# Last routing pass: normed rows move to ScalarE, and the next rows are transposed ahead of the present ranks

## The chip, the cores and the metric

One NeuronCore of one Trainium2 chip runs the whole program. The metric is the device time of one launch in microseconds (us). A program runs on five engines that each have their own queue: TensorE (PE, with its weight loads listed apart as PEld), VectorE (DVE), ScalarE (ACT), GpSimd (POOL) and SyncE (SP, which here only issues DMAs). An engine takes its instructions strictly in the order in which they were written; engines wait for one another on semaphores.

## What is computed

The reference is a two-layer graph network on 6250 nodes of 256 features. Layer 0 adds a graph convolution, a linear attention block and a top-1 expert layer; layer 1 adds a second graph convolution, four linear attention blocks and a top-2 mixture of six experts. The part that the change touches is the start of that last mixture. Cut to what matters, with `x` of shape (6250, 256):

```python
x  = x + gnn(xn) + mix(xn)                       # gnn: deg_isqrt * agg @ weight
z  = (x - mean) / sqrt(var + 1e-5)               # layernorm over 256 features
rh = relu(z @ router_w1 + router_b1)             # 256 -> 128
p  = softmax(rh @ router_w2 + router_b2)         # 6 experts
top_w, top_i = top_k(p, 2);  w = softmax(top_w)  # two experts and their shares for each row
out = x + sum over the two of  w * expert(z)     # experts run after this pass
```

## The kernel before

The 6250 rows are 50 tiles of 125 rows (125 SBUF partitions). The pass that the change edits ("C1" in the code) takes four tiles at a time: 13 groups, numbered 0 to 12, the last with two tiles only. Each of its engines runs a Python loop `for j in range(-2, NP): body_c1(j)` that is unrolled into straight code, so "body j" names one stretch of each engine's queue. The work of three groups is interleaved in a body:

- On TensorE (L2800 to L2845), in this order: `hT` of group j+2 (32 transposing matmuls that sum two sources, L2808), `gnn` of group j+2 (16 matmuls, helper line L2379), `rank` of group j (10 matmuls that count, for each row and expert, the rows before it, L2822, L2824, L2826), `zT` of group j+1 (8 transposes of the normed rows, helper line L2370), `rh` of group j+1 (8 matmuls, L2836), `logit` of group j+1 (8 small matmuls, L2843).
- On ScalarE (L1271 to L1291): the copy of `hT` (j+2) out of PSUM; `pexp` (j), the exponential of the softmax on 24 numbers a row; `gexp` (j), the exponential for the two shares on 4 numbers a row; the copy of `zT` (j+1); the ReLU of `rh` (j+1). All go through one helper, so every row of ScalarE has line L1115.
- On VectorE (L2174 to L2257): `x3`, `stats`, `mean` of group j+1 (the new x and its mean and variance), then `logit`, `lmax`, `lsub` of j, then the inverse square root of j+1 in 13 short steps (L2209 and L1330 to L1336), then `lsum` to `pair` and `gdif` of j (L2213 to L2229), then `row` and `z` of j+1 (L2233, and L2237: four instructions that write `(x - mean) * rstd` into the row buffer ZR), then `gsum` to `acc` of j (L2242 to L2255), which wait for `gexp` and for `rank`. The name `made` sends a step and makes VectorE wait for its own result before the next.
- On GpSimd (L1081 to L1088): for each tile of group j two indirect DMAs that scatter the rows of ZR to the experts' lists in memory, after VectorE's `index` of j. ZR has three buffers, used in turn.
- On SyncE: after `hT` of a group the load of the next group's rows, two expert weights, and the store of an earlier group's x3. After the pass it stores six pads behind the experts' lists (L948), waits for those and for all scatters, and then loads the first expert tile (L961).

`pair` (which row chose which experts) is what `rank` waits for on TensorE; `z` is what `zT` waits for. In the code before, TensorE takes them in this order:

```python
wait(pe, c1_dve.done("pair", j));   rank ...
wait(pe, c1_dve.done("z", j + 1));  zT ...
wait(pe, c1_act.done("zT", j + 1)); rh ...
```

The pass follows four attention layers and precedes the expert stage, which cannot start until the pass, the scatters and the pads are done.

Of the kernel before, what the change touches and what calls it, by code (L numbers as in the profile page):

```python
# [28 lines left out]
T = 125  # L29
# [68 lines left out]
def named(now, *names):  # L98

    return [(x, now) for x in names]  # L100
# [10 lines left out]

C1_PE = named(2, "hT", "gnn") + named(0, "rank") + named(1, "zT", "rh", "logit")
C1_ACT = named(2, "hT") + named(0, "pexp", "gexp") + named(1, "zT", "rh")
C1_DVE = (named(1, "x3", "stats", "mean") + named(0, "logit", "lmax", "lsub") + named(1, *RSQRT)
          + named(0, "lsum", "lrec", "p", "max", "arg", "argf", "one", "pair", "gdif") + named(1, "row", "z")
          + named(0, "gsum", "g1", "g2", "at", "prod", "pos", "index", "add", "acc"))
# [208 lines left out]
def build(nc, a, out):  # L325
    ctx = ExitStack()
    with ctx:
# [175 lines left out]
        LG4, MX4, IX4, STAT4, MV4 = (x[:, :, :, :].rearrange("p s t e -> p (s t) e") for x in (LG, MX, IX, STAT, MV))  # L503
        LM4, GD4, GA4, RV4, RY4, RT4 = (four(x) for x in (LM, GD, GA, RV, RY, RT))
        pad_at = carve(NEXP1, 1)
        pad_rows = carve(NEXP1, 1).bitcast(I32)
# [471 lines left out]
        def _(pool):  # L978
# [101 lines left out]

            for j in range(NP):  # L1081
                wait(pool, c1_dve.done("index", j))
                hold(pool)
                for n in range(2 * len_of(j)):
                    for k in range(2):
                        nc.gpsimd.indirect_dma_start(
                            out=zs_d, out_offset=bass.IndirectOffsetOnAxis(ap=POS[:, 4 * j + n, k:k + 1], axis=0),
                            in_=ZR[j % ZN][:, n, :], in_offset=None).then_inc(z_scattered[j % ZN], 16)  # L1088
# [24 lines left out]
        def _(act):  # L1113
# [157 lines left out]
            def body_c1(j):  # L1271
# [5 lines left out]
                if 0 <= j:  # L1277
                    n = 2 * len_of(j)
                    wait(act, c1_dve.done("lsub", j))
                    move(LG4[:, 0:n, 0:NEXP1], LG4[:, 0:n, 0:NEXP1], ACT.Exp).then_inc(*c1_act.add("pexp", j))  # L1280
                    wait(act, c1_dve.done("gdif", j))
                    move(GD4[:, 0:n], GD4[:, 0:n], ACT.Exp).then_inc(*c1_act.add("gexp", j))
                if 0 <= j + 1 < NP:
                    wait(act, c1_pe.done("zT", j + 1))
                    for s in (slots_of(j + 1)):
                        ins = move(QF[s], pfeat(PA[s]))
                    ins.then_inc(*c1_act.add("zT", j + 1))
                    wait(act, c1_pe.done("rh", j + 1))
                    for s in (slots_of(j + 1)):
                        ins = move(HT[:, s, 0, :], PC[s][:, 0:CH], ACT.Relu, bias=col("rh_b", 0))  # L1290
                    ins.then_inc(*c1_act.add("rh", j + 1))  # L1291
# [31 lines left out]
        def _(dve):  # L1323
# [850 lines left out]
            def body_c1(j):  # L2174
# [30 lines left out]
                if 0 <= j + 1 < NP:  # L2205
                    def norm_mark(k, ins):
                        made(RSQRT[k], ins, j + 1)

                    norm_mark(0, nc.vector.tensor_scalar(RV4[:, 0:r], MV4[:, 0:r, 1], EPS, None, ALU.add))  # L2209
                    rsqrt(RV4[:, 0:r], RY4[:, 0:r], RT4[:, 0:r], GUESS, norm_mark)  # L2210
                if j >= 0:
                    wait(dve, c1_act.done("pexp", j))
# [16 lines left out]
                    made("gdif", nc.vector.tensor_tensor(GD4[:, 0:n], MX4[:, 0:n, 1], MX4[:, 0:n, 0], ALU.subtract))  # L2229
                if 0 <= j + 1 < NP:  # L2230
                    if j + 1 >= ZN:
                        wait(dve, (z_scattered[(j + 1) % ZN], 64 * sum(len_of(i) for i in range((j + 1) % ZN, j + 1, ZN))))
                    nc.vector.tensor_copy(ZR[(j + 1) % ZN][:, 0:r, ROW:ROW + 1],  # L2233
                                          ROWID[:, ch:ch + r].rearrange("p (t u) -> p t u", u=1))\
                        .then_inc(*c1_dve.add("row", j + 1))
                    for t in range(r):
                        ins = nc.vector.tensor_scalar(ZR[(j + 1) % ZN][:, t, 0:D], XM[:, ch + t, :],  # L2237
                                                      MV4[:, t, 0:1], RY4[:, t:t + 1], ALU.subtract, ALU.mult)
                    ins.then_inc(*c1_dve.add("z", j + 1))
                if j >= 0:  # L2240
# [124 lines left out]
        def _(pe):  # L2365
# [434 lines left out]
            def body_c1(j):  # L2800
                if j + 2 < NP:
# [13 lines left out]
                    for s in (slots_of(j + 2)):  # L2815
                        ins = tokens(ptok(PB[s]), FT[s], w1_gnn)
                    ins.then_inc(*c1_pe.add("gnn", j + 2))
                if j >= 0:
                    n = 2 * len_of(j)
# [8 lines left out]
                if 0 <= j + 1 < NP:  # L2828
                    wait(pe, c1_dve.done("z", j + 1))
                    for s in (slots_of(j + 1)):  # L2830
                        ins = turn_tok(pfeat(PA[s]), ZR[(j + 1) % ZN][:, 2 * s:2 * s + 2, :])
                    ins.then_inc(*c1_pe.add("zT", j + 1))
                    wait(pe, c1_act.done("zT", j + 1))
# [105 lines left out]
```

## Time and profile before

| what | value |
|---|---|
| time, median of 3 runs | 6170.95 us (6168.45 to 6172.38) |
| the profiled execution's own time | 6176.16 us |
| its span, from the first to the last instruction | 6174.4 us |
| busy: PE, PEld, DVE | 5219.2, 4400.5, 3351.4 us |
| busy: ACT, POOL | 1347.2, 3934.7 us |
| mean granted TensorE clock | 0.942 of full speed |
| the pass C1 in the span | about 5597.7 us to 5825 us |

The profile lists instructions in order of time, one line for a run of like instructions: start, duration, engine, line, operation, tiles, count, and in brackets how long the engine had been idle before and what ended that. The chain of waits is found by walking back from the last instruction to whatever released it; where a piece of work is on that chain, making it shorter can make the program shorter. PEclk is the share of TensorE's full clock (2.4 GHz) that the chip granted; 0.50 is 1.2 GHz.

### The profile page before, as it was taken

The page shows a single profiled execution, that of the slowest core. Times are in us where ns is not written, and L with a number is a line of the kernel's source. Part 1 is how long each engine was busy: PE and PEld are TensorE (multiplying, and loading weights), DVE is VectorE, ACT ScalarE, POOL GpSimd, SP SyncE. Part 2 cuts the span into 40 slices and gives each one's busy share as a digit, 9 for nine tenths or more (in the row PEclk, how much of TensorE's full clock was granted, in tenths as well). Part 3 has the DMA queues.
Part 4 walks back from the last instruction along what each step waited for, and adds up shares of the span by engine and source line. Part 5 has one row for each costly group of instructions (what it writes and reads, how often), then busy time and mean ns, then how long its engine had stood idle before and what let it go on. Part 6 is the DMA issues. An engine that isn't in the chain of part 4 may idle for free.

```text
span 6174.4 us, 88136 instructions
## 1 busy us (share of the span) xinstructions
PE 5219.2 (85%) x24825; PEld 4400.5 (71%) x24825; DVE 3351.4 (54%) x9920; ACT 1347.2 (22%) x3057; POOL 3934.7 (64%) x4345
## 2 busy tenths in 40 slices
PE   0255667389999999989999899899999999997698
PEld 0154555267777777778888788687888878886587
DVE  9867666545555555547344634464454654445632
ACT  0011111011111111124223422142111421111254
POOL 5777777765555555588888887405767046763555
PEclk9977788699999999999999999999999999999899
DMA  1022222233333333711001100213333124354454
GB/s 44 24 72 83 57 57 67 74 109 97 102 98 98 98 101 97 91 40 53 14 17 28 50 16 21 72 44 96 106 99 99 58 86 118 111 103 119 127 93 73
DMA packets 323178, 465.05 MB, mean 75 GB/s; under 512 B 98998, under 2 KB 253050, under 8 KB 322866
## 3 DMA queue, kind: packets, MB, share of 16 engines
q0 software_dynamic: 163312, 261.71, 18.4%
q1 hardware_dynamic: 159554, 199.67, 10.8%
q8 instruction: 136, 2.23, 0.2%
q14 instruction: 176, 1.44, 0.1%
HBM read 359.22 MB, written 102.61 MB: 75 GB/s over the span
## 4 chain that ended last, share of the span: by engine, by line
PE 69%; DMA 10%; DVE 8%; POOL 7%; issue 4%; ACT 1%; DVEq 0%; SPq 0%; POOLq 0%; ACTq 0%
PE bank L2379 19%; PE bank L2390 14%; DMA scratch_sorted<-sb_FREE 7%; POOL scratch_sorted L1028 6%; PE bank L2425 6%; PE bank L2607 6%; PE bank L2440 5%; PE bank L2589 5%; PE bank L2873 3%; PE bank L2732 3%; DMA sb_rows<-scratch_xn,sb_row_of 3%; PE bank L2370 2%; PE bank L2915 1%; DVE sb_STATE L1511 1%; PE bank L2584 1%
## 5 line engine op out<-in xcount | busy, mean ns | idle before, releaser
L1035 POOL DMA_INDIRECT sb_rows<-scratch_xn,sb_row_of x1760 | 1718.3, 976 | 1437.9 <-PE bank L2425 608.9
L1028 POOL DMA_INDIRECT scratch_sorted<-sb_FREE x1564 | 1605.3, 1026 | 486.4 <-issue 329.8
L2390 PE MATMUL bank<-sb_work_FT,sb_W 128*128 128x250 f32 x4400 | 1010.4, 381 | 20.1 <-ACT sb_work_FT L1115 15.6
L1115 ACT ACTIVATE sb_HT<-bank,sb_cols 128x250 f32<-128x250 f32 x1333 | 553.8, 467 | 1986.5 <-PE bank L2589 1062.0
L2390 PEld LDWEIGHTS bank<-sb_work_FT,sb_W 128*128 128x128 f32 x4400 | 848.0, 194 | 135.9 <-ACT sb_work_FT L1115 23.2
L2379 PE MATMUL bank<-sb_W,sb_HT 128*125 128x256 f32 x4000 | 893.4, 380 | 0.7 <-ACT sb_HT L1115 0.7
L2379 PEld LDWEIGHTS bank<-sb_W,sb_HT 128*125 128x125 f32 x4000 | 752.4, 188 | 114.9 <-ACT sb_HT L1115 1.1
L2440 PE MATMUL bank<-sb_rows,sb_work_TM 128*125 128x257 f32 x1760 | 468.2, 389 | 70.0 <-DMA sb_rows<-scratch_xn,sb_row_of 68.3
L1780 DVE TENSOR_TENSOR sb_FREE<-sb_FREE,bank 125x257 f32 x440 | 186.1, 423 | 624.2 <-PE bank L2425 589.0
L1835 DVE TENSOR_TENSOR sb_STATE<-sb_STATE,bank 125x257 f32 x440 | 185.8, 422 | 621.3 <-PE bank L2440 590.7
L2425 PE MATMUL bank<-sb_rows,sb_work_TM 128*125 128x257 f32 x1760 | 441.7, 390 | 37.4 <-DMA sb_rows<-scratch_xn,sb_row_of 27.8
L2440 PEld LDWEIGHTS bank<-sb_rows,sb_work_TM 128*125 128x125 f32 x1760 | 327.6, 190 | 141.5 <-issue 48.2
L2425 PEld LDWEIGHTS bank<-sb_rows,sb_work_TM 128*125 128x125 f32 x1760 | 325.2, 190 | 114.9 <-DMA sb_rows<-scratch_xn,sb_row_of 39.9
L1115 ACT ACTIVATE sb_work_FT<-bank,sb_cols 128x250 f32<-128x250 f32 x400 | 192.4, 566 | 927.0 <-PE bank L2370 909.8
L2589 PE MATMUL bank<-sb_work_FT,sb_FREE 128*128 128x250 f32 x1600 | 391.6, 387 | 0.0
L2607 PE MATMUL bank<-sb_FREE,sb_HT 128*125 128x256 f32 x1600 | 383.7, 383 | 0.0
L2379 PE MATMUL bank<-sb_W,sb_work_FT 128*125 128x256 f32 x1600 | 367.2, 385 | 16.3 <-ACT sb_work_FT L1115 16.2
L2379 PEld LDWEIGHTS bank<-sb_W,sb_work_FT 128*125 128x125 f32 x1600 | 299.2, 191 | 65.8 <-ACT sb_work_FT L1115 18.5
L2589 PEld LDWEIGHTS bank<-sb_work_FT,sb_FREE 128*128 128x128 f32 x1600 | 287.3, 189 | 67.2 <-issue 41.2
L2607 PEld LDWEIGHTS bank<-sb_FREE,sb_HT 128*125 128x125 f32 x1600 | 293.3, 188 | 48.8 <-issue 8.3
L1045 POOL MEMSET sb_rest<- 128x320 f32 x782 | 298.9, 382 | 0.4
L2077 DVE TENSOR_TENSOR sb_STATE<-sb_STATE,bank 125x512 f32 (+1 forms) x100 | 66.7, 685 | 428.4 <-PE bank L2379 428.4
(390 smaller groups left out, 7042.3 us busy)
## 6 DMA issues: line engine op xcount, KB each, us to landing
sb_rows<-scratch_xn,sb_row_of POOLq DMA_INDIRECT x1760, 2.8
scratch_sorted<-sb_FREE POOLq DMA_INDIRECT x1564, 2.4
scratch_qT<-sb_work_QF SPq DMA_DIRECT2D x100, 250.0 KB
sb_work_QF<-scratch_qT SPq DMA_DIRECT2D x100, 250.0 KB
sb_HT<-scratch_zs SPq DMA_DIRECT2D x54, 261.0 KB, 3.1
sb_work_XC<-in_x SPq DMA_DIRECT2D x50, 250.0 KB
sb_work_ZT<-scratch_xn SPq DMA_DIRECT2D x50, 250.0 KB
sb_W<-in_L_mix_W SPq DMA_DIRECT2D x9, 1024.0 KB
```

The costliest lines, as they stand in the source:

```text
L1028: nc.gpsimd.indirect_dma_start(out=sorted_d[e], out_offset=bass.IndirectOffsetOnAxis(ap=pos[e][0:n, c:c + 1], axis=0), in_=rec[e][0:n, 2 * ...
L1035: nc.gpsimd.indirect_dma_start(out=rows[:, t % RING, 0:D], out_offset=None, in_=table, in_offset=bass.IndirectOffsetOnAxis(ap=row_of[:, t: ...
L1045: nc.gpsimd.memset(rest[:], 0.0).then_inc(rested, 1)
L1115: return nc.scalar.activation(dst, source, func, **k)
L1780: nc.vector.tensor_tensor(sums, sums, PSUMS[g % 2][0:T, 0:D + 1].rearrange("p (u n) -> p u n", u=1), ALU.add).then_inc(group_added, 1)
L1835: nc.vector.tensor_tensor(sums, sums, PSUMS[g % 2][0:T, 0:D + 1].rearrange("p (u n) -> p u n", u=1), ALU.add).then_inc(group_added, 1)
L2379: ins = nc.tensor.matmul(dst[:, t, :], source[:, k, T * t:T * t + T], w[:, k, :], start=(begin and k == k0 and t == 0), stop=(end and k == ...
L2390: ins = nc.tensor.matmul(dst[:, b, :], w[:, k0 + k, 128 * (b0 + b):128 * (b0 + b) + 128], source[:, k, :], start=(n == 0), stop=(n == 2 * ...
L2425: nc.tensor.matmul(PSUMS[u // 2 % 2][0:T, 0:D + 1], onehot[:, u, :], rows[:, u, :], start=(u % 2 == 0), stop=(u % 2 == 1)).then_inc(row_fr ...
L2440: nc.tensor.matmul(PSUMS[g % 2][0:T, 0:D + 1], onehot[:, u % RING, :], rows[:, u % RING, :], start=(u % 2 == 0), stop=(u % 2 == 1)).then_i ...
L2589: ins = nc.tensor.matmul(acc[:, b, :], w0_up[:, k, at:at + 128], FT[j % 2][:, k, :], start=False, stop=(k == 1), skip_group_check=True)
L2607: ins = nc.tensor.matmul(acc[:, t, :], HT[:, j % 2, (2 * p + b) % 4, T * t:T * t + T], w0_down[:, 2 * p + b, :], start=False, stop=(p == 7 ...
```

## The change

ScalarE computes the normed rows in place of VectorE, as `Identity(x * rstd + offset)` with both numbers taken per row; VectorE makes `offset = -mean * rstd` (a new short step on at most four numbers a row) and writes `row` right behind the inverse square root, ahead of `lsum`. TensorE takes `zT` of group j+1 ahead of `rank` of group j. On ScalarE the copy of `zT` of group j+1 stands ahead of `gexp` of group j. GpSimd's scatter waits for ScalarE's `z` as well, and VectorE waits for the previous `z` before it overwrites the inverse square roots.

```diff
@@ ScalarE, body_c1
                     move(LG4[:, 0:n, 0:NEXP1], LG4[:, 0:n, 0:NEXP1], ACT.Exp).then_inc(*c1_act.add("pexp", j))
-                    wait(act, c1_dve.done("gdif", j))
-                    move(GD4[:, 0:n], GD4[:, 0:n], ACT.Exp).then_inc(*c1_act.add("gexp", j))
+                if 0 <= j + 1 < NP:
+                    wait(act, c1_dve.done("row", j + 1))
+                    for t in range(2 * len_of(j + 1)):
+                        ins = move(ZR[(j + 1) % ZN][:, t, 0:D], XM[:, 4 * (j + 1) + t, :], ACT.Identity,
+                                   bias=OFFSET[:, t:t + 1], scale=RY4[:, t:t + 1])
+                    ins.then_inc(*c1_act.add("z", j + 1))
                 if 0 <= j + 1 < NP:
                     wait(act, c1_pe.done("zT", j + 1))
                     for s in (slots_of(j + 1)):
                         ins = move(QF[s], pfeat(PA[s]))
                     ins.then_inc(*c1_act.add("zT", j + 1))
+                if 0 <= j:
+                    wait(act, c1_dve.done("gdif", j))
+                    move(GD4[:, 0:n], GD4[:, 0:n], ACT.Exp).then_inc(*c1_act.add("gexp", j))
+                if 0 <= j + 1 < NP:
                     wait(act, c1_pe.done("rh", j + 1))
@@ VectorE, body_c1
+                    if j >= 0:
+                        wait(dve, c1_act.done("z", j))
                     norm_mark(0, nc.vector.tensor_scalar(RV4[:, 0:r], MV4[:, 0:r, 1], EPS, None, ALU.add))
                     rsqrt(RV4[:, 0:r], RY4[:, 0:r], RT4[:, 0:r], GUESS, norm_mark)
+                    nc.vector.scalar_tensor_tensor(OFFSET[:, 0:r], MV4[:, 0:r, 0], -1.0, RY4[:, 0:r],
+                                                   ALU.mult, ALU.mult).then_inc(*c1_dve.add("offset", j + 1))
+                    if j + 1 >= ZN:
+                        wait(dve, (z_scattered[(j + 1) % ZN], 64 * sum(len_of(i) for i in range((j + 1) % ZN, j + 1, ZN))))
+                    nc.vector.tensor_copy(ZR[(j + 1) % ZN][:, 0:r, ROW:ROW + 1],
+                                          ROWID[:, ch:ch + r].rearrange("p (t u) -> p t u", u=1))\
+                        .then_inc(*c1_dve.add("row", j + 1))
...
-                if 0 <= j + 1 < NP:
-                    if j + 1 >= ZN:
-                        wait(dve, (z_scattered[(j + 1) % ZN], 64 * sum(len_of(i) for i in range((j + 1) % ZN, j + 1, ZN))))
-                    nc.vector.tensor_copy(ZR[(j + 1) % ZN][:, 0:r, ROW:ROW + 1],
-                                          ROWID[:, ch:ch + r].rearrange("p (t u) -> p t u", u=1))\
-                        .then_inc(*c1_dve.add("row", j + 1))
-                    for t in range(r):
-                        ins = nc.vector.tensor_scalar(ZR[(j + 1) % ZN][:, t, 0:D], XM[:, ch + t, :],
-                                                      MV4[:, t, 0:1], RY4[:, t:t + 1], ALU.subtract, ALU.mult)
-                    ins.then_inc(*c1_dve.add("z", j + 1))
@@ TensorE, body_c1
                     ins.then_inc(*c1_pe.add("gnn", j + 2))
+                if 0 <= j + 1 < NP:
+                    wait(pe, c1_act.done("z", j + 1))
+                    for s in (slots_of(j + 1)):
+                        ins = turn_tok(pfeat(PA[s]), ZR[(j + 1) % ZN][:, 2 * s:2 * s + 2, :])
+                    ins.then_inc(*c1_pe.add("zT", j + 1))
                 if j >= 0:
                     n = 2 * len_of(j)
                     wait(pe, c1_dve.done("pair", j))
...
                 if 0 <= j + 1 < NP:
-                    wait(pe, c1_dve.done("z", j + 1))
-                    for s in (slots_of(j + 1)):
-                        ins = turn_tok(pfeat(PA[s]), ZR[(j + 1) % ZN][:, 2 * s:2 * s + 2, :])
-                    ins.then_inc(*c1_pe.add("zT", j + 1))
                     wait(pe, c1_act.done("zT", j + 1))
@@ GpSimd
             for j in range(NP):
+                wait(pool, c1_act.done("z", j))
                 wait(pool, c1_dve.done("index", j))
```

## Rows read from the trace of the kernel before

**Rows 1.** Chain of waits, body 3: start us, duration us, what, count.
```profile
5679.70 3.69 PE bank L2808 x32
5683.41 1.07 ACT sb_work_FT L1115 x2
5684.53 3.72 PE bank L2379 x16
5688.39 0.64 PE bank L2824 x6
5689.26 0.90 PE bank L2370 x8
5690.19 1.07 ACT sb_work_QF L1115 x2
5691.31 1.97 PE bank L2836 x8
...
5695.22 3.69 PE bank L2808 x32
```

**Rows 2.** Order of time, VectorE and ScalarE, end of body 2 and body 3.
```profile
5673.31 0.16 DVE L2242 TENSOR_SCALAR sb_GA<-sb_GD 125x4 f32<-125x4 f32 x1
...
5675.32 1.66 DVE L2186 SCALAR_TENSOR_TENSOR sb_STATE<-bank,sb_DY,sb_STATE 125x256 f32<-125x256 f32 x4
...
5679.81 0.18 DVE L2200 TENSOR_TENSOR sb_LG<-bank,sb_rowS 125x24 f32<-125x24 f32 x1 [0.84 <-PE bank L2843]
...
5680.46 0.17 DVE L2209 TENSOR_SCALAR sb_RV<-sb_MV 125x4 f32<-125x4 f32 x1
...
5684.36 0.23 ACT L1115 ACTIVATE sb_LG<-sb_LG 125x24 f32<-125x24 f32 x1
...
5684.69 0.18 DVE L2213 TENSOR_REDUCE sb_LM<-sb_LG 125x4 f32<-125x24 f32 x1 [1.34 <-ACT sb_LG L1115]
...
5687.02 0.19 DVE L2228 TENSOR_TENSOR sb_srec<-sb_srec 125x32 f32<-125x32 f32 x1
...
5687.53 1.38 DVE L2237 TENSOR_SCALAR sb_HT<-sb_STATE,sb_MV,sb_RY 125x256 f32<-125x256 f32 x4
```

**Rows 3.** ScalarE's groups by shape, whole span: count, busy us, mean ns, idle.
```profile
L1115 ACT ACTIVATE sb_work_FT<-bank,sb_cols 128x250 f32<-128x250 f32 x400 | 192.4, 566 | 927.0 <-PE bank L2370 909.8 <-DVE sb_work_ZT L1368 17.0
...
L1115 ACT ACTIVATE sb_work_KT<-sb_work_KT,sb_srec 128x256 f32<-128x256 f32 x56 | 25.4, 501 | 47.6 <-DVE sb_work_KT L2359 47.6
```

**Rows 4.** Order of time, body 0.
```profile
5630.40 0.22 ACT L1115 ACTIVATE sb_LG<-sb_LG 125x24 f32<-125x24 f32 x1
...
5633.30 0.40 PE L2822 MATMUL bank<-sb_srec,sb_lower 125*125 125x32 f32 x2 [0.44 <-DVE sb_srec L2228]
...
5635.00 1.07 PE L2370 MATMUL bank<-sb_ident,sb_HT 125*128 125x125 f32 x8 [0.41 <-DVE sb_HT L2237]
...
5637.22 3.70 PE L2836 MATMUL bank<-sb_work_QF,sb_W 128*128 128x250 f32 x8 [1.15 <-ACT sb_work_QF L1115]
```

**Rows 5.** Stretches: length, busy us (count) of PE, PEld, DVE, ACT, POOL, PEclk, DMA, GB/s.
```profile
5630.00:5645.00 15.00, 12.07 (x55) 9.81 (x54) 9.86 (x51) 2.71 (x7) 6.11 (x6) 0.72 0.47 137
5645.00:5660.00 15.00, 12.69 (x68) 11.24 (x68) 10.33 (x54) 2.45 (x6) 5.73 (x5) 0.84 0.46 127
...
5691.00:5706.00 15.00, 12.29 (x82) 10.89 (x82) 11.40 (x60) 2.76 (x8) 9.45 (x8) 1.00 0.50 149
```

**Rows 6.** Chain of waits, bodies 10 and 11 and the end of the pass.
```profile
5797.03 1.94 PE bank L2370 x8
...
5811.72 0.63 PE bank L2822 x2
...
5814.03 0.90 PE bank L2370 x4
...
5835.06 4.65 DMA scratch_zs<-sb_rows
```

**Rows 7.** Order of time, GpSimd: the first and the last of the final twelve scatters.
```profile
5815.96 1.18 POOL L1086 DMA_INDIRECT scratch_zs<-sb_rows,sb_srec  x1 [5.07 <-DVE sb_srec L2255]
...
5832.28 1.17 POOL L1086 DMA_INDIRECT scratch_zs<-sb_HT,sb_srec  x1 [0.31 <-issue]
```

More of the change, by code:

```diff
@@ L109 @@
           + named(1, "x1", "stats", "mean", *RSQRT, "z", "logit", "max", "arg", "argf", "one", "oneT", "mask"))
[L112 to L115, printed above, removed]
+C1_PE = named(2, "hT", "gnn") + named(1, "zT") + named(0, "rank") + named(1, "rh", "logit")
+C1_ACT = named(2, "hT") + named(0, "pexp") + named(1, "z", "zT") + named(0, "gexp") + named(1, "rh")
+C1_DVE = (named(1, "x3", "stats", "mean") + named(0, "logit", "lmax", "lsub") + named(1, *RSQRT, "offset", "row")
+          + named(0, "lsum", "lrec", "p", "max", "arg", "argf", "one", "pair", "gdif")
           + named(0, "gsum", "g1", "g2", "at", "prod", "pos", "index", "add", "acc"))
@@ L504, in build @@
         LM4, GD4, GA4, RV4, RY4, RT4 = (four(x) for x in (LM, GD, GA, RV, RY, RT))
+        OFFSET = carve(4, T)
         pad_at = carve(NEXP1, 1)
```

## The prediction

> **What bounds the kernel now.** I read the chain of waits first, through the stretch that the change edits. In a settled body [rows 1] it never leaves TensorE except for three evacuations by ScalarE: `hT`, wait for its copy, `gnn`, `rank`, `zT`, wait for its copy, `rh`, ReLU, `logit`, and `hT` again 15.52 us later (5679.70 to 5695.22). So the pass is bound by TensorE's written order, and what can be gained is what stands on that order without need. `rank` does: from the end of `gnn` (5684.53 + 3.72 = 5688.25) to the start of `zT` (5689.26) it takes 1.01 us, and no later TensorE step of the body uses it. From the start of the `zT` copy to `rh` TensorE then stands for 5691.31 - 5690.19 = 1.12 us.
>
> Then the order of time on VectorE and ScalarE [rows 2], to see who is late. VectorE waits twice a body: 0.84 us for the `logit` matmuls and 1.34 us for `pexp`, which ScalarE takes behind the `hT` copy. It is near the bound, with 2.18 us of slack, and loses `z`: 1.38 us for its four instructions.
>
> **The change part by part.** I call C the start of the `zT` copy on ScalarE and follow one body from C to the next.
>
> TensorE's path. From C: 1.12 to `rh`; `rh`, ReLU and `logit` 3.91 (5691.31 to 5695.22); `hT` 3.71; wait for its copy 1.12; `gnn` 3.72; then at once `zT`, 0.93 to the next C (5689.26 to 5690.19). Sum 14.51, against 15.52: 1.01 less [rows 1]. `rank` now runs beside the 1.12 us copy, and its 1.01 fits with 0.1 to spare at the full clock. It costs nothing as long as the copy covers it; at the half clock its price is 2.31 (5811.72 to 5814.03, [rows 6]), and then 1.2 us stick out, ahead of `rh` in TensorE's queue.
>
> The new ring. `gexp` is now queued behind the `zT` copy on ScalarE, and VectorE's tail, `gsum` to `acc`, waits for it; behind that tail in VectorE's queue stand `x3`, the statistics and the inverse root of the next group, from which ScalarE makes `z`, for which TensorE's `zT` waits. Its length, from rows 2: `pexp` starts 0.95 after the copy ahead of it [rows 1, 2], and `lsum` follows 0.33 later, so `gsum` at C + 1.28; 2.01 to `x3` (5673.31 to 5675.32): C + 3.29. From there VectorE needs 5679.81 - 0.84 - 5675.32 = 3.65: C + 6.95. The `logit` matmuls are ready at about C + 5.1 now, so VectorE's first wait is gone and VectorE is the late one. `logit` to `lsub` 0.65: C + 7.60; inverse root 5684.69 - 1.34 - 5680.46 = 2.89: C + 10.5. `offset` and `row` are two short steps of a kind that takes 0.17 here; they are issued without waiting on each other, so 0.3 (between 0.2 and 0.4): C + 10.8. Then `z` on ScalarE.
>
> The trace has no ScalarE pass over 125x256 that reads SBUF with two numbers per row. The nearest are 0.50 us (SBUF, one number a row, 256 wide) and 0.57 us (PSUM, two numbers, 250 wide) [rows 3]; four of them at 0.6 without overlap are 2.4, VectorE's own price is 1.38, and I take 2.1, near the ScalarE rows with a little overlap. So `z` ends at C + 12.9, and `zT` adds 0.93 plus a hand-over of 0.05: the ring is 13.9 us (13.2 to 14.3), below TensorE's 14.51. ScalarE is free for `z`: `pexp` is over at about C + 10.0, ahead of `row`. `pair` comes 2.52 us after `lsum`, at C + 13.3, ahead of the end of `zT`, so `rank` doesn't wait either. VectorE's new wait at the end of a body is idle time that costs nothing.
>
> The page "ScalarE: Activation LUTs" of the Trainium skill (Rules for kernel authors) speaks against this move: multiplies and adds belong on VectorE. By its figures (186 ns + 0.833 ns per element + 93 ns for each number per row, 93 ns of overlap) four passes would be an estimated 2.06 us, against the 1.38 us that the trace shows for VectorE. In engine time the trace agrees that it is a loss; the rows say that ScalarE has that time and VectorE hasn't.
>
> Other queues. VectorE's `row` waits for the scatters of three groups before, and now about 2 us earlier in the body. Eight scatters take 8 x 1.48 = 11.9 us ((5832.28 - 5815.96) / 11 = 1.48, [rows 7]), under the new 14.5, so that wait stays met. The loads that SyncE issues after `hT` have 10.8 us until the next `hT`, 11.8 before; no settled body waited for them. GpSimd's extra wait, on `z`, is met long before `index`. Each is nothing, and could not gain.
>
> Now the sum over bodies, in saved us:
> Body 0. `pexp` is late there (5630.40, [rows 4]); `gnn` ends at 5633.30 - 0.44 = 5632.86, and before, TensorE waited for `pair` and again for `z`, so `rh` starts at 5637.22. With `z` from ScalarE at 5630.62 + 2.1 = 5632.7, `zT` starts at 5632.86, the copy at 5633.79 and `rh` at 5634.91: 2.3 saved.
> Bodies 1 to 9: 9 x 1.01 = 9.1.
> Body 10. Groups run out, `hT` and `gnn` are half as long, and VectorE sets the pace: the chain has `zT` at 5797.03 for 1.94 us at the half clock [rows 6]. The ring gives 13.9, or 14.9 with such a `zT`, where before it is 15.7 from copy to copy (I add to the rows the copy of body 9 at 5783.28 as 6 x 15.52 after 5690.19 gives it, and 5797.03 + 1.97); but `rank` at the half clock sticks out by 1.2. Between -0.4 and +1.7; 0.5 taken.
> Body 11. Before, `pair`, `rank` (2.31), `zT` and its copy follow one another. After, only `rank` stands between `pair` and `rh`, since `zT` went ahead: the two tiles' `zT` (0.90, [rows 6]) and their copy (half of the 1.07 of [rows 1] and a hand-over, 0.6) are gone from the path, less 0.3 for `offset` and `row` ahead of `lsum`: 1.2.
> Sum 13.1.
>
> The clock. Two stretches of 15 us granted 0.72 and 0.84, where settled ones have 1.00 [rows 5]. At two levels, 1.2 and 2.4 GHz, that is 8.4 and 4.8 us at the lower, which took 6.6 us from TensorE. What it did before it first fell: the small matmuls of `rank`, a wait of 0.41 us for `z`, `zT`, and the wait of 1.15 us for the copy [rows 4]; `rh` at 5637.22 is the first slow work. The change takes the first wait away and puts `rank` into the second. But settled bodies have `rank`, `zT` and the 1.12 us too, and kept the full clock. So between 0 and 6.6 comes back; I take 2.4, about a third.
>
> Total 15.5 us. The profiled execution took 6176.16 us, 5.2 over the median of the runs; 15.5 off it is 6160.7, and off the median 6155.5.
>
> **The rivals.** What a measurement of this kernel can tell from no change is about 0.2%, 12.3 us: the line is at 6158.6.
>
> (a) The forecast, the order of TensorE binds before and after: 6155.5, from 6150 (all of the clock back) to 6161 (none, and body 10 at its low end with 0.1 a body lost). For it: the chain of rows 1. Chance 0.69.
>
> (b) The ring binds. The point is a `z` of 2.1 + 0.6 = 2.7 us on ScalarE, or VectorE steps that get slower by as much in their new neighbourhood. With 0.8 us a pass, 3.2 us, the ring is 15.0 and a body saves 0.5: 9 x 0.5 + 2.3 + 1.2 = 8.0, 6163. Against it: no ScalarE row of this width is over 0.57 us. Chance 0.17.
>
> (c) The clock falls more often, because body ends are now closer and each fall meets a `rank` that sticks out: one fall costs about 1.7 for `rh` (3.70 against 1.97, [rows 1, 4]) and 1.2 for `rank`. Three more of them eat 8.7 of 13.1: 6166.5. Against it: TensorE's idle share falls. Chance 0.10.
>
> (d) Slower. `gexp` behind the copy makes VectorE's whole tail late, and the ring is longer than the old body. It decides from 15.52, that is from 0.9 us a pass of `z`; each 0.1 us beyond costs 1.0 over ten bodies, and 3.5 us are gained at both ends all the same. At 17.1 us: 10 x 1.6 - 3.5 = 12.5 slower, 6183.5. Nothing in the rows is near it. Chance 0.04.
>
> **How the numbers follow.** (a) is the likeliest, so 6155.5. The range reaches into (b) and (c) and to the clock's full return: 6148 to 6166, leaving about 0.15 out. Of (a) about five sixths lie under 6158.6, with a little of (b): faster 0.60; the rest of (a) to (c) is within 0.2%: 0.36; slower 0.04.
>
> **What would show it.** Right: a settled body of about 14.5 us from `hT` to `hT`; `zT` right behind `gnn` without idle time on TensorE; `rank` beside the copy, `rh` some 1.1 us after the copy's start; VectorE without a wait for `logit`, and waiting about 2 us for `gexp`; four `z` of about 2.1 us on ScalarE, begun by `row`; body 0 with `rh` 2.3 us earlier. Wrong: TensorE idle ahead of `zT` with ScalarE's `z` as releaser (b); more slices under 1.00 granted (c); the last scatter landing after the pads, which finish at 5835.06 + 4.65 now, some 2 to 3 us behind it [rows 6, 7], though `index` of group 11 gains about 1.4 us less than the pads do.

## The result, and the profile after

The changed kernel takes 6157.23 us, the median of 14 runs (6151.49 to 6165.49), beside 6172.41 us for the kernel before (14 runs, 6168.45 to 6183.18). The ratio is 0.9974, with the interval 0.9966 to 0.9981: between 11.7 and 21.0 us less, 16.0 by the ratio. The forecast was 15.5 us less, and 6155.5. The sum came out nearly right; of its terms one was too high by about 2.7 us and another too low by 3, as will be seen.

The profiled execution of the changed kernel took 6152.2 us, its span 6150.4, and the page has its engines so (busy us, share of the span, instructions; VectorE has 21.7 us less than before and ScalarE 21.5 more: in the main the `z` of all bodies has gone from one to the other):

```profile
span 6150.4 us, 88151 instructions
...
PE 5201.7 (85%) x24825; PEld 4391.1 (71%) x24825; DVE 3329.7 (54%) x9883; ACT 1368.7 (22%) x3107; POOL 3937.0 (64%) x4345
```

The two profiled spans differ by 24.0 us, and not all of that is the change. Body 0 begins with a `hT` at 5617.98 us after and 5624.17 before, though ahead of it only the two first bodies were touched, which fill the pipeline and took 26.48 us after and 26.43 before. In the other profiles of this study it lies anywhere from 5619 to 5629. So 6 us of the 24 are the spread of one execution against another, and what follows counts from body 0 only.

**A settled body.** The chain of waits of the changed kernel, the body that answers to [rows 1] (start us, duration us, what, count):

```profile
5677.65 3.69 PE bank L2817 x32
5681.35 1.07 ACT sb_work_FT L1117 x2
5682.47 3.72 PE bank L2388 x16
5686.19 0.87 PE bank L2379 x8
5687.08 1.07 ACT sb_work_QF L1117 x2
5688.20 1.97 PE bank L2846 x8
5690.20 0.84 ACT sb_HT L1117 x2
5691.08 1.04 PE bank L2853 x8
5692.12 3.69 PE bank L2817 x32
```

From `hT` (L2817) to `hT` it is 14.47 us, where it was 15.52. `zT` (L2379) starts at 5686.19, the moment `gnn` (L2388) ends, and `rank` is no longer in the chain at all. The order of time on all engines shows where it went and who is late now:

```profile
5680.21 0.20 DVE L2221 TENSOR_SCALAR sb_RV<-sb_MV 125x4 f32<-125x4 f32 x1
...
5682.92 0.46 DVE L2227 COPY sb_rows<-sb_srec 125x4 f32<-125x4 f32 x1
5682.99 0.39 DVE L2232 TENSOR_REDUCE sb_LM<-sb_LG 125x4 f32<-125x24 f32 x1
5683.42 2.07 ACT L1117 ACTIVATE sb_rows<-sb_STATE,sb_srec,sb_RY 125x256 f32<-125x256 f32 x4 [0.89 <-DVE sb_LM L2232]
...
5685.56 0.19 DVE L2247 TENSOR_TENSOR sb_srec<-sb_srec 125x32 f32<-125x32 f32 x1
...
5686.03 1.02 PE L2379 MATMUL bank<-sb_ident,sb_rows 125*128 125x125 f32 x8
...
5687.02 0.80 PE L2838 MATMUL bank<-sb_srec,sb_ones 125*125 125x24 f32 x6
...
5687.68 0.38 PE L2840 MATMUL bank<-sb_srec,sb_ones 125*125 125x32 f32 x2
...
5688.20 1.96 PE L2846 MATMUL bank<-sb_work_QF,sb_W 128*128 128x250 f32 x8
...
5688.34 0.17 DVE L2251 TENSOR_SCALAR sb_GA<-sb_GD 125x4 f32<-125x4 f32 x1 [2.39 <-ACT sb_GD L1117]
...
5694.04 0.18 DVE L2210 TENSOR_TENSOR sb_LG<-bank,sb_rowS 125x24 f32<-125x24 f32 x1
```

The reader is to see four things. `z` on ScalarE begins at 5683.42, behind `row` (L2227), and its four passes end at 5685.49, 0.54 us before `zT` wants them: the ring has that much slack. `pair` (L2247) is there at 5685.75, before `rank` (its later matmuls are L2838 and L2840) gets its turn beside the copy, which runs from 5687.08 to 5688.15; `rank` ends at 5688.06, and `rh` (L2846) follows 0.14 us later. VectorE waits 2.39 us for `gexp` (at 5688.34, with ScalarE's `sb_GD` as releaser), and no longer at all for the `logit` matmuls (L2210 has no bracket).

**The clock.** Stretches of 15 us (length, busy us with counts of PE, PEld, DVE, ACT, POOL, then PEclk, DMA share, GB/s), the ones that answer to [rows 5]:

```profile
5621.00:5636.00 15.00, 12.78 (x81) 11.37 (x80) 9.34 (x52) 6.52 (x13) 3.76 (x4) 0.93 0.40 121
5636.00:5651.00 15.00, 12.79 (x83) 11.47 (x83) 9.93 (x54) 5.11 (x12) 8.77 (x8) 0.95 0.54 154
```

0.93 and 0.95, where the kernel before had 0.72 and 0.84. One fall is left in bodies 0 to 9, in a `hT` of 5.32 us at 5632.60.

**The end of the pass.** The chain of waits after the last body, first the kernel after, then a row of before that is not among [rows 6] (its last transfer is there):

```profile
5801.19 1.07 SPq L948
...
5810.23 5.86 DMA scratch_zs<-sb_rows
```

```profile
5826.78 0.58 SPq L947
```

and the order of time for the last `hT` of each and the last scatter of after (its answer of before is in [rows 7]):

```profile
5788.17 0.47 PE L2808 MATMUL bank<-sb_ident,sb_work_ZT 125*128 125x125 f32 x2
```

```profile
5764.34 0.47 PE L2817 MATMUL bank<-sb_ident,sb_work_ZT 125*128 125x125 f32 x2
...
5808.39 1.17 POOL L1088 DMA_INDIRECT scratch_zs<-sb_HT,sb_srec  x1 [0.30 <-issue]
```

Counted from the start H of that last `hT` (5788.17 and 5764.34):

| us after H | before | after |
|---|---|---|
| VectorE takes the last `logit` | 31.14 | 29.30 |
| first address read of the pads | 38.61 | 36.85 |
| last pad issued | 46.89 | 45.89 |
| last scatter starts | 44.11 | 44.05 |
| last pad landed | 51.54 | 51.75 |
| second expert turn on TensorE | 56.67 | 56.85 |

A turn transposes the rows of one expert tile; the second is taken as the end, since the first expert layer is queued behind it. The first turn comes at 55.28 us in both kernels. 1.84 us are gained at the last `logit`, and at the end of the pass nothing is left of them. Where they went is the question of e9 and e10. (The second profiles of the two kernels, e5 and e1, have the last `logit` at 30.54 and 30.63, so even that gain is not steady.)

Altogether body 0's `hT` to the second expert turn took 203.21 us after and 220.67 before, 204.78 and 217.51 in e1 and e5.

### The profile page after: what moved, and what is told of

Its sections match the earlier page's. It is cut to its first block, busy times and chain, and to the rows that moved or that the text cites. A ratio compares the mean times of both kernels' runs of the same rounds, so it can differ in the third digit from the quotient of the medians.

```text
span 6150.4 us, 88151 instructions
## 1 busy us (share of the span) xinstructions
PE 5201.7 (85%) x24825; PEld 4391.1 (71%) x24825; DVE 3329.7 (54%) x9883; ACT 1368.7 (22%) x3107; POOL 3937.0 (64%) x4345
## 3 DMA queue, kind: packets, MB, share of 16 engines
q1 hardware_dynamic: 159554, 199.67, 10.8%
## 4 chain that ended last, share of the span: by engine, by line
PE 69%; DMA 10%; DVE 8%; POOL 7%; issue 4%; ACT 1%; DVEq 0%; SPq 0%; POOLq 0%; ACTq 0%
PE bank L2388 19%; PE bank L2399 14%; POOL scratch_sorted L1029 7%; DMA scratch_sorted<-sb_FREE 7%; PE bank L2434 6%; PE bank L2616 6%; PE bank L2449 6%; PE bank L2598 5%; PE bank L2883 3%; PE bank L2741 3%; PE bank L2379 2%; DMA sb_rows<-scratch_xn,sb_row_of 2%; PE bank L2925 1%; DVE sb_STATE L1521 1%; PE bank L2593 1%
## 5 line engine op out<-in xcount | busy, mean ns | idle before, releaser
L2388 PE MATMUL bank<-sb_W,sb_HT 128*125 128x256 f32 x4000 | 893.4, 380 | 0.7 <-ACT sb_HT L1117 0.7
L2388 PEld LDWEIGHTS bank<-sb_W,sb_HT 128*125 128x125 f32 x4000 | 752.5, 188 | 115.2 <-ACT sb_HT L1117 1.1
L2388 PE MATMUL bank<-sb_W,sb_work_FT 128*125 128x256 f32 x1600 | 361.6, 381 | 19.6 <-ACT sb_work_FT L1117 19.6
L2388 PEld LDWEIGHTS bank<-sb_W,sb_work_FT 128*125 128x125 f32 x1600 | 294.9, 188 | 66.4 <-ACT sb_work_FT L1117 18.5
```

The lines of the kernel that those rows point to most:

```text
L2388: ins = nc.tensor.matmul(dst[:, t, :], source[:, k, T * t:T * t + T], w[:, k, :], start=(begin and k == k0 and t == 0), stop=(end and k == ...
```

## The experiments

Each ran beside the kernel before; ratios are to that. "H" is the start of the last `hT`, as above. Lines of code are those of the changed kernel; edits are diffs against it.

**e1 and e5: both kernels once more.** No edit.

> The changed kernel itself, a second profile. Theory (TensorE's order binds before and after): settled bodies again 14.47 us from hT to hT, as in the first profile; bodies 0 to 2 may differ by the clock, between 14.5 and 18 us each; the whole about 16 us under the kernel before. Rival (a good part of the 24 us between the two profiled spans is the change): the stretch ahead of the pass would again be some 6 us shorter than in the kernel before. If that stretch moves by several us between two profiles of this one kernel, those 6 us are no part of the change.

6158.40 us (8 runs), ratio 0.9977 (0.9967 to 0.9988). Settled bodies 14.47, one `hT` of 5.31. The end of the pass was longer, 58.44 us from H to the second expert turn.

> The kernel before, a second profile. Theory: settled bodies 15.52 us again, and the slower bodies come wherever the clock falls, not always in bodies 0 to 2; the time that the lower clock takes from the pass differs between the two profiles by some us. Rival (the fall in bodies 0 and 1 belongs to the stretch of rank, the wait for z and zT): bodies 0 and 1 are slow again by 3 to 4 us each.

6176.73 us in the profiled execution. Settled bodies 15.52 again. The chain of waits of this second profile of before has two `rh` at the lower clock in bodies 0 to 9:

```profile
5641.12 3.65 PE bank L2836 x8
...
5784.23 3.48 PE bank L2836 x8
```

The falls are a habit of this order and not of one execution (body 0 has one in both profiles), but where the others come and what they cost varies: bodies 0 to 9 took 164.00 us in the first profile and 161.46 in this one.

**e2: `rank` back ahead of `zT`.** `z` stays on ScalarE; only TensorE's order is undone: the block that is taken out stands again behind `rank`.

```diff
-C1_PE = named(2, "hT", "gnn") + named(1, "zT") + named(0, "rank") + named(1, "rh", "logit")
+C1_PE = named(2, "hT", "gnn") + named(0, "rank") + named(1, "zT", "rh", "logit")
...
-                if 0 <= j + 1 < NP:
-                    wait(pe, c1_act.done("z", j + 1))
-                    for s in (slots_of(j + 1)):
-                        ins = turn_tok(pfeat(PA[s]), ZR[(j + 1) % ZN][:, 2 * s:2 * s + 2, :])
-                    ins.then_inc(*c1_pe.add("zT", j + 1))
                 if j >= 0:
                     n = 2 * len_of(j)
                     wait(pe, c1_dve.done("pair", j))
```

> The changed kernel with rank put back ahead of zT on TensorE; z stays on ScalarE, gexp stays behind the zT copy. Theory (the order on TensorE is the gain): settled bodies are back at about 15.5 us, rank stands again between gnn and zT, 9 x 1.04 = 9.4 us are lost and about 0.8 of the 2.3 in body 0 remains; some 10 to 12 us over the changed kernel, 3 to 6 us under the kernel before. Rival (VectorE was the bound and relieving it of z is the gain): the time stays within 3 us of the changed kernel.

6178.59 us (11 runs), ratio 1.0006 (0.9997 to 1.0015). The whole gain is gone, and more than I expected. Its settled bodies are 15.52 again, in bodies 6 to 9. In bodies 2 to 5 they are 17.1 to 17.2, since the clock falls in three of them ahead of `rh`, and once at `hT`; and the pass ends with the last scatter. Its chain of waits:

```profile
5703.25 3.65 PE bank L2846 x8
...
5708.85 5.32 PE bank L2817 x32
...
5836.26 7.39 DMA scratch_zs<-sb_HT,sb_srec
```

So the order on TensorE is the gain, by what is saved of the body and by falls of the clock that do not happen.

**e3: `z` back on VectorE.** TensorE's new order stays; `z` follows `row`, ahead of `lsum`, and there is no `offset`.

```diff
-                    for t in range(2 * len_of(j + 1)):
-                        ins = move(ZR[(j + 1) % ZN][:, t, 0:D], XM[:, 4 * (j + 1) + t, :], ACT.Identity,
-                                   bias=OFFSET[:, t:t + 1], scale=RY4[:, t:t + 1])
...
+                    for t in range(r):
+                        ins = nc.vector.tensor_scalar(ZR[(j + 1) % ZN][:, t, 0:D], XM[:, ch + t, :],
+                                                      MV4[:, t, 0:1], RY4[:, t:t + 1], ALU.subtract, ALU.mult)
```

> The changed kernel with z back on VectorE, but early, right behind the inverse root and ahead of lsum; zT stays ahead of rank. Theory: zT doesn't wait (z ready at about C + 12.1 against 13.2), but pair comes 1.4 us later, at C + 14.7, 0.2 us behind the end of zT, so rank sticks out by about 0.15 us behind the copy: settled bodies about 14.6 us, 1.4 us over nine bodies and about 1.3 in bodies 10 and 11; some 3 us over the changed kernel, 12 to 14 us under the kernel before. So ScalarE's part is worth 3 us of the 16. Rival (z on ScalarE is what lets the bodies shrink): bodies of over 15 us, 9 us or more over the changed kernel.

6155.98 us (11 runs), ratio 0.9975 (0.9966 to 0.9984), the same as the changed kernel; bodies of 14.47, so the 0.15 us a body that I expected to be lost are not there. The move of `z` to ScalarE is worth nothing that can be measured. The order of time shows why:

```profile
5687.00 1.55 DVE L2220 TENSOR_SCALAR sb_rows<-sb_STATE,sb_MV,sb_RY 125x256 f32<-125x256 f32 x4
...
5690.79 0.20 DVE L2240 TENSOR_TENSOR sb_srec<-sb_srec 125x32 f32<-125x32 f32 x1
...
5691.05 0.40 PE L2829 MATMUL bank<-sb_srec,sb_lower 125*125 125x32 f32 x2
5691.15 1.07 ACT L1116 ACTIVATE sb_work_QF<-bank 128x500 f32<-128x500 f32 x2 [4.55 <-PE bank L2372]
```

`z` takes 1.55 us on VectorE and delays `pair` to 5690.99, which is just as `zT` ends; `rank` starts at 5691.05, the copy at 5691.15, and `rh` begins 1.12 us after the copy's start, as in the changed kernel. The idle time that VectorE has behind this, for `gexp`, shrinks from 2.39 to 1.21 us. In both kernels `z` is done early, ahead of `lsum`; which engine does it is open while both have time. That it has to be early was not run by itself. By an estimate from the changed kernel's rows, VectorE would have `gdif` behind it at 5685.96, and its 1.38 us for `z` would then end some 1.3 us after `zT` could begin.

**e4: `z` written twice.** Eight passes on ScalarE in place of four; the first four go into `QF`, which the copy of `zT` overwrites later.

```diff
                 if 0 <= j + 1 < NP:
                     wait(act, c1_dve.done("row", j + 1))
+                    for t in range(2 * len_of(j + 1)):
+                        move(QF[t // 2][0:T, t % 2, :], XM[:, 4 * (j + 1) + t, 0:CH], ACT.Identity,
+                             bias=OFFSET[:, t:t + 1], scale=RY4[:, t:t + 1])
```

> The changed kernel with ScalarE's z made twice: first into a buffer that nobody reads before it is overwritten, 250 wide, then as before. It adds about 2.0 us to the ring. Theory (the ring is 13.9 us and TensorE's path 14.47): the ring binds at 15.9, TensorE waits for z ahead of zT in each body by about 1.4 us, 9 x 1.4 + 2 in body 0, 2 in body 10 and 1 in body 11: some 17 to 19 us over the changed kernel, so slightly over the kernel before. Rival (ScalarE's z is well hidden, with slack of 2 us or more): no difference beyond 2 us.

6182.15 us (11 runs), ratio 1.0012 (1.0003 to 1.0021): 24 us over the changed kernel (6158.40 in e1), where I expected 17 to 19. The chain of waits of a settled body:

```profile
5698.63 2.05 ACT sb_work_QF L1117 x4
5700.69 1.97 ACT sb_rows L1117 x4
...
5702.70 1.09 PE bank L2382 x8
...
5704.93 3.58 PE bank L2849 x8
```

TensorE's `zT` now stands behind ScalarE's eight passes (4.03 us), so the ring that the prediction drew up, VectorE's statistics to `z` to `zT`, is real and becomes the bound. Beyond that point each wait also costs clock: `rh` at 3.58, bodies of 16.0 to 17.6 us, and two stretches of 16 us granted 0.79. By that the price was above what the ring alone would be.

**e6: `gexp` ahead of the copy of `zT`** on ScalarE (order `pexp`, `z`, `gexp`, `zT`, `rh`).

```diff
+                if 0 <= j:
+                    wait(act, c1_dve.done("gdif", j))
+                    move(GD4[:, 0:n], GD4[:, 0:n], ACT.Exp).then_inc(*c1_act.add("gexp", j))
                 if 0 <= j + 1 < NP:
                     wait(act, c1_pe.done("zT", j + 1))
...
-                if 0 <= j:
-                    wait(act, c1_dve.done("gdif", j))
-                    move(GD4[:, 0:n], GD4[:, 0:n], ACT.Exp).then_inc(*c1_act.add("gexp", j))
```

> The changed kernel with gexp put back ahead of the zT copy on ScalarE. Theory (gexp behind the copy lengthens only the ring, which has 0.5 us of slack): settled bodies unchanged at 14.47; VectorE's tail starts earlier and its next wait is for rank; the ring is about 0.8 us shorter, which shows in body 10 alone; 0 to 2 us under the changed kernel. Rival (the copy is delayed by gexp's wait for gdif, which was the purpose of the move): bodies of about 14.7 us or more, 2 us or more over the changed kernel.

6153.55 us (6 runs), ratio 0.9969 (0.9957 to 0.9981), not to be told from the changed kernel. Bodies of 14.47 as before; the pass ends 55.55 us after H, where it was 56.85 and 58.44.

**e7: `logit` one step later.** The `logit` of a group is put right behind the next but one `hT`, so that TensorE does not stand for the ReLU, and VectorE's inverse root, `offset` and `row` go ahead of `logit`.

```diff
-C1_PE = named(2, "hT", "gnn") + named(1, "zT") + named(0, "rank") + named(1, "rh", "logit")
+C1_PE = named(2, "hT") + named(0, "logit") + named(2, "gnn") + named(1, "zT") + named(0, "rank") + named(1, "rh")
-C1_DVE = (named(1, "x3", "stats", "mean") + named(0, "logit", "lmax", "lsub") + named(1, *RSQRT, "offset", "row")
+C1_DVE = (named(1, "x3", "stats", "mean", *RSQRT, "offset", "row") + named(0, "logit", "lmax", "lsub")
```

> The changed kernel with logit put behind the next hT on TensorE, into the wait for hT's copy, and the inverse root ahead of logit on VectorE. TensorE's path then loses the wait for the ReLU and the logit matmuls: 14.47 - 0.88 - 1.04 = 12.55 us. Theory: the ring takes over: VectorE reaches the inverse root at C + 6.95 and logit at C + 10.1, pexp at C + 10.8, z behind it to C + 13.2, zT to C + 14.2: bodies of 14.2 us, 3 us under the changed kernel. Rival (TensorE's path binds on): 12.6 us, some 18 us under it. Should z wait for more than pexp, it is slower than the changed kernel.

6148.29 us (5 runs), ratio 0.9958 (0.9944 to 0.9972). Bodies settle at 14.0, after a start that alternates from 12.4 to 15.9: the ring through `gexp` is now longer than TensorE's own path. Against the changed kernel the ratios give 10 to 12 us less, more than the 3 expected; bodies 0 to 9 account for 5.8 to 7.4 of it (138.92 us against 144.73 to 146.36). TensorE waits for `z` here, and two `rh` ran at the lower clock; one of them:

```profile
5646.06 1.07 PE L2379 MATMUL bank<-sb_ident,sb_rows 125*128 125x125 f32 x8 [1.49 <-ACT sb_rows L1117]
...
5648.65 3.39 PE L2855 MATMUL bank<-sb_work_QF,sb_W 128*128 128x250 f32 x8
```

**e8: e7 and e6 together**, the version that the experiments point to.

> The kernel of the row before with gexp also ahead of the zT copy. Theory: where the ring binds, shortening it pays: the tail's wait is then for rank, x3 starts at C + 2.5 instead of C + 3.3, and the ring is 13.3 us: bodies of about 13.4, 10 to 12 us under the changed kernel. Rival: the ring isn't what binds there, and the time is that of the row before.

6137.59 us (5 runs, 6133.60 to 6140.73), ratio 0.9941 (0.9927 to 0.9955), the fastest of all: 37 us under the kernel before, about 20 under the changed one, where I expected 10 to 12. Bodies of 13.2 us. Body 0 to the second expert turn took 188.16 us, 13.5 to 16.6 less than in the changed kernel, e1 and e9; the rest of the 20 is not in this stretch of the profile. `gexp` ahead of the copy is worth 0.8 us a body here and nothing in e6, since only here is the ring the bound. The chain of waits is now mostly VectorE:

```profile
5696.17 0.25 PE bank L2849 x2
5696.51 0.20 DVE sb_srec L2255
...
5697.91 1.67 DVE sb_STATE L2196 x4
5699.67 1.42 DVE sb_STAT L2202 x4
...
5705.51 1.97 ACT sb_HT L1117 x4
5707.53 1.07 PE bank L2379 x8
```

From `rank` (L2849) through VectorE's tail, `x3` (L2196), the statistics (L2202) and the inverse root to `z` on ScalarE and `zT`: a cycle in which nobody has slack.

**e9 and e10: who sets the end of the pass.** At the end twelve scatters from GpSimd and six pads from SyncE are on their way to memory together, and the load of the first expert rows waits for all of them. In e9 the pads are issued later, by two address reads that nothing uses; in e10 half of them come from ScalarE, which has nothing to do there.

```diff
             sp.wait_ge(pads_ready, 2)
+            for e in range(2):
+                sp.value_load(pad_rows[0:1, e:e + 1], min_val=0, max_val=NEXP1 * CAP - TILE)
             for e in range(NEXP1):
```

> The changed kernel with two more address reads on SyncE ahead of the six zero stores (pads), so that all six are issued later, by about 1.0 to 2.0 us (reads took 0.31 to 1.20 us in the changed kernel). In all eight profiles whose pass ends alike the last store into the expert rows landed 7.4 to 7.95 us after GpSimd started its last scatter, however early or late the last pad was issued behind it (1.1 to 3.1 us). Theory S, the scatters set the end, the pads land with them in the same queues' time: the end stays 7.4 to 8.0 us behind the last scatter's start, tail 55 to 57 us. Theory P, SyncE's reads and the issue of the pads set it: the end comes 1.0 to 2.0 us later against the last scatter, 8.7 to 9.7 us.

```diff
-            for e in range(NEXP1):
+            for e in range(NEXP1 // 2):
...
+            act.wait_ge(pads_ready, 2)
+            for e in range(NEXP1 // 2, NEXP1):
+                at = act.value_load(pad_rows[0:1, e:e + 1], min_val=0, max_val=NEXP1 * CAP - TILE)
+                act.dma_start(zs_d[bass.ds(at, TILE), :].rearrange("(p u) n -> p (u n)", u=2), zero_rows)\
+                    .then_inc(pads_stored, 16)
```

> The changed kernel with three of the six zero stores issued by ScalarE, idle there, and three by SyncE: the last pad is issued about 3.5 to 4.5 us earlier, near +40 us after body 10's hT where it was +44.3. Theory S (the scatters set the end): the last landing stays 7.0 to 8.0 us behind the start of the last scatter, the tail stays 54 to 57 us, the time is that of the changed kernel within 3 us (about 6155 to 6160). Theory P (the pads' issue sets it): the end comes 3 us earlier or more, tail 51 to 53 us, time 6153 to 6155, and the chain goes through the last scatter only then.

The row of the last transfer in the chain of waits, e9 and then e10:

```profile
5815.34 4.27 DMA scratch_zs<-sb_rows
```

```profile
5818.37 6.43 DMA scratch_zs<-sb_HT,sb_srec
```

| us | after | e9 | e10 |
|---|---|---|---|
| last pad issued, after H | 45.89 | 47.52 | 41.70 |
| last scatter starts, after H | 44.05 | 44.00 | 44.72 |
| last landing, after H | 51.75 | 51.79 | 51.15 |
| last landing behind the last scatter's start | 7.70 | 7.79 | 6.43 |

In e9 the last pad is issued 1.63 us later and the end does not move: its landing shrinks from 5.86 us to 4.27. In e10 it is issued 4.2 us earlier (45.89 is the time to count from, and not the 44.3 of e10's expectation) and the end comes 1.3 us earlier against the scatter; the last to land is then the scatter itself. So the end follows the start of the last scatter and hardly the issue of the pads, as theory S has it, though 6.43 lies outside its 7.0 to 8.0. e2 agrees, against the 1.1 to 3.1 us of e9's expectation: its last pad was issued 0.08 us behind the last scatter's start (48.43 and 48.35 after H), and the end came 7.39 us behind that start.

These runs move the pads and do not take them away, so they leave open what the pads cost as transfers. The trace of the kernel before shows that it can be much. Two stretches, one with scatters alone and one with pads beside them (the last three numbers are PEclk, the DMA engines' busy share and GB/s); then the queues from 5826.17 to 5840.17 us (packets, MB, share of the 16 DMA engines; the first is the pads'); then the first and the last scatter of [rows 7] with the us from their start to their landing:

```profile
5822.17:5824.17 2.00, 1.44 (x6) 1.33 (x6) 1.04 (x7) 0.20 (x1) 1.70 (x2) 0.50 0.35 86
5832.17:5834.17 2.00, 0.00 (x0) 0.00 (x0) 0.00 (x0) 0.00 (x0) 1.17 (x1) 0.50 0.85 222
...
q1 hardware_dynamic: 864, 1.60, 38.1%
q0 software_dynamic: 785, 0.82, 23.8%
...
scratch_zs<-sb_rows,sb_srec POOLq DMA_INDIRECT x1, 3.8
...
scratch_zs<-sb_HT,sb_srec POOLq DMA_INDIRECT x1, 7.0
```

Pads and scatters have queues of their own and share the engines, whose busy share goes from 0.35 to 0.85 when the pads come; a scatter then lands 7.0 us after its start where it took 3.8. The difference, up to 3.2 us of the end, may be the pads' (an estimate from these rows; no run leaves them out). The times, 6154.73 us for one execution of e9 and 6155.56 us (8 runs), ratio 0.9969 (0.9958 to 0.9979), for e10, are those of the changed kernel.

**e11: the fastest kernel with the pads on two engines.**

> The kernel of e8_logit_late_gexp_ahead with three of the six zero stores issued by ScalarE. Theory S: its time, 6137.6 us, within 3 us, tail 53 to 55 us. Theory P: 3 to 4 us less, 6134, tail about 51 us. The settled bodies stay at 13.2 us in both.

6139.52 us (4 runs), ratio 0.9947 (0.9930 to 0.9963), no different from e8. The end lies 6.02 us behind the last scatter's start, 6.86 in e8.

## Why the prediction was right, point by point

**TensorE's path, 15.52 to 14.51: right.** 14.47 measured in every settled body of six profiles with `zT` ahead of `rank` (the changed kernel, e1, e3, e6, e9, e10). e2 puts back 15.52 by that order alone. The 1.01 us of `rank` is hidden beside the copy as reckoned.

**The ring, 13.9 by the sum: right in its order, and not the bound.** `z` begins 10.81 us after C (5683.42 less 5672.61, which is 14.47 ahead of the copy at 5687.08) against 10.8, and takes 2.07 us against the 2.1 taken: 12.88 against 12.9. `pair` was reckoned at 13.3 and came at 13.14 (5685.75). e4 shows that it becomes the bound once `z` is longer. That the start of `z` fits to 0.01 us is in part luck: the inverse root began at C + 7.60 (5680.21) as reckoned and `row` ended 3.17 us later against 3.19, but within that `row` alone took 0.46, where 0.3 stood for it and `offset` together. Rivals (b) and (d) fell for the reason given: a pass takes 590 ns, as the larger of the two groups of the changed kernel has it (count, busy us, mean ns, idle before it):

```profile
L1117 ACT ACTIVATE sb_HT<-sb_STATE,sb_srec,sb_RY 125x256 f32<-125x256 f32 x34 | 17.7, 590 | 9.7 <-DVE sb_LM L2232 5.4 <-DVE sb_HT L2227 4.3
```

The page "ScalarE: Activation LUTs" of the Trainium skill (Rules for kernel authors) wants such work on VectorE. The trace agrees that VectorE is cheaper (1.55 us in e3, 1.38 before), but no time hangs on it, as e3 and the changed kernel are equal. By the figures of that page of the Trainium skill (What ACT_TABLE_LOAD costs) the four passes were an estimated 2.06 us; the trace agrees, with 2.07.

**Body 0 and bodies 1 to 9, 2.3 + 9.1 = 11.4: right.** Body 0 without falls of the clock was 16.84 us before (18.52 less 1.68 for the one slow `rh` of e5), and bodies 1 to 9 nine times 15.52: 156.5. The changed order without a fall takes 144.73 (e3, e9 and e10 each). 11.8 saved.

**The clock, 2.4 of a possible 6.6: the mechanism was right, its size too small.** Bodies 0 to 9 took 164.00 and 161.46 us in the two profiles of before, so falls cost 7.5 and 5.0. In the six profiles with `zT` ahead they took 144.73 to 146.36, so 0 or 1.6, by one slow `hT`. About 5.4 us came back on average, with only two profiles on the side of before. The reason I gave for taking a third was that settled bodies had `rank`, `zT` and the wait of 1.12 us too and kept their clock. The rows say otherwise: with `rank` ahead of `zT`, 7 of 30 `rh` in bodies 0 to 9 ran at the lower clock (2 of before, 2 of e5, 3 of e2), and in e2 the settled bodies 2 to 4 among them; in those six profiles with `zT` ahead, none of 60. What TensorE did before those falls is the small matmuls of `rank`, `zT` and then a wait of 1.15 us; what it does now in that place is `rank` beside the copy with a wait of 0.14 us. The order as such is not the cause: e4, e7, e8 and e11 have `zT` ahead too, TensorE waits there for `z`, and 7 of their 40 `rh` fell (4, 2, 0 and 1). Over all thirteen profiles, 14 of the 44 `rh` with a wait of 0.69 to 1.73 us somewhere between `gnn` and `rh` ran at the lower clock, and none of the 86 whose longest wait there was under 0.6. So the wait, not its place, goes with the falls. It is not enough for one (30 of the 44 kept the clock), and why one wait is followed by a fall and the next is not stays open. Of the six profiles only two are of the changed kernel; those had 1.6 each, so 4.6 came back by them alone.

**Rival (c), the clock falls more often: fell.** It fell less often.

**Bodies 10 and 11, 0.5 + 1.2: this is the step that failed.** Inside the bodies part of the gain came: VectorE has the last `logit` at 29.26 to 30.63 us after H in the four profiles of these bodies (the changed kernel, e1, e9, e10) against 31.14 and 30.54, about 1.0 us earlier on average. But the prediction counted it to the end of the pass, through the pads, and took the scatters as landed 2 to 3 us ahead of the pads: "the last scatter landing after the pads" was named as a sign that it would be wrong. In fact the last scatter landed 0.45 us ahead of the last pad before (5832.28 + 7.0, the row shown with e9 and e10, against 5839.71) and 0.18 after, and the end already hung on it: in the kernel before, too, the last landing comes 7.43 us behind the last scatter's start and 7.47 in e5, in the changed kernel 7.70 and in e1 7.95. Issuing the pads 1.6 us later did not move that (7.79, e9), and 4.2 us earlier moved it by 1.3 (e10). A pad's 4.65 us of [rows 6] is no price of its own: issued 1.63 us later the last pad took 4.27 us in place of 5.86 (e9), beside scatters on the same DMA engines. And the scatters gained nothing, as reckoned: the first of the last twelve follows `index` of group 11 at 27.79 us after H before and 27.72 after. So of 1.7 us none arrived. With e1 and e9 beside it the end of the pass, H to the second expert turn, is 56.85 to 58.44 us against 56.67 and 56.05 before: about 1 us longer on average, not 1.7 shorter. That 1 us is inside the spread of 1.6 between executions of the same code, which is not explained, nor is the first address read of SyncE, 1.07 us in the changed kernel and 0.58 before: e9 says that it doesn't matter for the end.

**The sum.** 11.8 + 5.4 - 1.0 = 16.2, beside 16.0 by the ratio. The forecast had 11.4 + 2.4 + 1.7 = 15.5. With the 4.6 us of the changed kernel's own two profiles in place of 5.4 the sum is 15.4. The likeliest case and the range held; that the total is so close is in part luck, as the 2.7 us too much and the 3.0 too little are opposite.

## What to carry to other kernels

When an engine that works in order is the bound, look in its written order for a step that nobody later on that engine waits for, and put it into a wait that the engine must stand through anyway; then find the ring that runs through the other engines, and check how much slack it has, because shortening the ring is worth nothing while the order binds (e6), shortening the order pays only down to the ring (e7), and the two together pay more (e8). A transfer's landing time that ends a chain is not a property of that transfer: vary when it is issued, and if the end stays, look at what shares the DMA engines with it. A term for a recovered clock should be taken from what the slow stretches cost, body by body, in more than one profile.

## What the runs showed of the hardware that I had not expected

- `row` (L2227) takes 0.46 us in the body shown, where it took 0.17 before and the short steps around it take 0.16 to 0.20. `lsum` (L2232), with 0.39, starts 0.07 us behind it and ends with it, at 5683.38, so the two cost 0.46 together. In e3, with `z` on VectorE, `row` takes 0.54, so ScalarE's passes do not make it long; what does is not shown.
- SyncE's reads of an address ahead of a pad take 0.31 to 1.20 us in one profile of the changed kernel. They are part of the 7.87 us that six pads take to issue.
- The first of the last twelve scatters, with scatters alone on the DMA engines, lands 3.8 us after its start; the last, with six pads of 261 KB beside it, 6.0 to 7.8 in the profiles that have its landing (all but e8).
- `hT` falls to the lower clock (5.3 us) at most once in bodies 0 to 9 in the six profiles with the new order, in three of them not at all, and this differs between profiles of one kernel. A profile of a single execution can't tell what the clock costs on average.
